# A graph layer's kernel restaged: edge weights counted by destination, and steps without edges finished in one instruction

### What does this kernel compute?

```python
h = jnp.maximum(_layernorm(x, axis=-1), 0.0)
seg = dst * r + edge_type
sums = jax.ops.segment_sum(h[src], seg, num_segments=n * r)
cnt = jax.ops.segment_sum(ones, seg, num_segments=n * r)
mean = (sums / jnp.maximum(cnt, 1.0)[:, None]).reshape(n, r, fin)
out = jnp.einsum('nri,rio->no', mean, W) + h @ W_root + bias
return x + jax.nn.relu(out)
```

### What does the change do?

The step kinds get a new first one, PRE, and other lengths: PRE 4, SORT 10, LINK 6, MSG 18, BRIDGE 4, AGG 25, ROOT 31. In PRE the rows go through (as one fp32 product) while VectorE works through the type lists between them. The sort permutes only the sources (108 columns instead of 224), and VectorE builds the lanes of every fourth batch of five. Edge tiles are worked in pairs, and a MSG step has six of them. Messages are stored without weights; the weights, counted from runs of equal destinations in tasks spread over the MSG steps, are multiplied into AGG's one-hot matrices. Rows are finished in place in a ring of nine buffers, and a buffer is loaded again once its store has landed. In a step without edges both pairs are finished by one VectorE instruction of 1024 elements over two PSUM banks. The rings of h and hT go from four to two.

```diff
-SLOTS = 4
-EDGE = 4
+XRING = 9
+MSLOTS, MTILES = 5, 6
+ASLOTS, ATILES = 4, 4
+PSLOTS = 4
...
-SPLIT = {SORT: (1,), MSG: (2, 5), BRIDGE: (0, 1), AGG: (0, 1, 2, 3, 4, 5), ROOT: (0, 1)}
-ORDERS = {MSG: ((None, 0), (None, 1), (0, None), (None, 2), (None, 3), (1, None)),
-          AGG: ((0, None), (None, 0), (None, 1), (1, None), (None, 2), (None, 3))}
+ORDER = {MSG: "EDEDE", AGG: "EDED"}
+SPLIT = {PRE: (), SORT: (1,), LINK: (0, 1), MSG: (0, 1), BRIDGE: (0, 1), AGG: (0, 1), ROOT: (0, 1)}
+PRE_STEPS, LINK_STEPS, BRIDGE_STEPS = 4, 6, 4
...
@@ SyncE @@
             def relay(st):
-                sp.wait_ge(x_out[st.slot], st.use(16, 16))
+                sp.wait_ge(x_out[st.xslot], st.x_landed)
                 sp.sem_inc(rows_out, 1)
+                if st.s + XRING < STEPS:
+                    load_x(st.s + XRING)
...
+            for st in pl.steps:
+                sp.wait_ge(fin_d, PAIRS * (st.s + 1))
...
+                sp.dma_start(node_rows(out, st), flat(xr[st.xslot])).then_inc(x_out[st.xslot], 16)
...
@@ GpSimd @@
             for b in range(BLOCKS):
-                wait(pool, s_perm, b - SORT_RING + 1)
-                nc.gpsimd.tensor_scalar(lanes[:, b % SORT_RING, :], iota_f[:, :], coll[:, b:b + 1], None,
-                                        ALU.is_equal).then_inc(s_lane, 1)
+                if not lanes_on_dve(b // BATCH):
+                    wait(pool, s_perm, b + 1 - RING)
+                    G.tensor_scalar(lanes[:, b % RING, :], iota_f[:, :], coll[:, b:b + 1], None,
+                                    ALU.is_equal).then_inc(s_lane, 1)
...
@@ VectorE @@
+            first_tasks = (take_types, rank_types, type_starts, places, own_places, take_sources, split_places, take_columns)
+            msg_tasks = {0: take_destinations, 1: destination_rows, 2: destination_columns, 3: same_rows,
+                         4: forward_runs, 5: backward_runs, 6: run_ends, 7: join_blocks, 8: forward_joined,
+                         9: backward_joined, 10: own_counts, 11: weights, 12: take_weights, 13: steps_needed}
...
             def one_hot_tiles(c):
+                for b in range(c * BATCH, (c + 1) * BATCH):
+                    wait(dve, s_perm, b + 1 - RING)
+                    if lanes_on_dve(c):
+                        V.tensor_scalar(lanes[:, b % RING, :], iota_f[:, :], coll[:, b:b + 1], None, ALU.is_equal)
+                    ins = V.tensor_scalar(tiles1[:, b % RING, :], iota_f[:, 0:TILES], colq[:, b:b + 1], cols_[:, b:b + 1],
+                                          ALU.is_equal, ALU.mult)
+                ins.then_inc(s_tile, 1)
...
             def select(st):
...
+                for k in range(ATILES):
+                    b = st.nth * ATILES + k
+                    ins = V.tensor_scalar(smat[st.nth % 2][:, k, :], smat[st.nth % 2][:, k, :], cold[:, b:b + 1],
+                                          wcol[:, b:b + 1], ALU.is_equal, ALU.mult)
...
             def finish(j):
...
                 elif st.kind == MSG:
-                    V.tensor_scalar(mbuf[u][:, edge, :], psO[v][:, 0, :],
-                                    wcol[:, bass.ds(st.nth(EDGE, edge), 1)], None, ALU.mult).then_inc(fin, 1)
+                    dve.wait_ge(prods, j.n + 1)
+                    V.tensor_copy(edge_x(st, j.pair), psO[:, v, :, :]).then_inc(fin_e, 1)
...
+            def finish_step(st):
+                v = st.jobs[0].n % PSLOTS
+                dve.wait_ge(prods, st.jobs[1].n + 1)
+                rows4 = flat(xr[st.xslot])
+                V.scalar_tensor_tensor(out=rows4, in0=psO[:, v:v + 2, :, :].rearrange("p v a f -> p (v a f)"), scalar=0.0,
+                                       in1=rows4, op0=ALU.max, op1=ALU.add).then_inc(fin_d, 2)
...
+                if st.kind == PRE:
+                    first_tasks[2 * st.nth]()
...
+                if far:
+                    bn(far, all_pairs(far))
+                split(pl.job(st.jobs[0].n + 1))
+                if st.kind == PRE:
+                    first_tasks[2 * st.nth + 1]()
...
+                if far:
+                    scales(far)
+                split(pl.job(st.jobs[1].n + 1))
+                finish_step(st)
...
@@ TensorE @@
             def permute(b):
...
-                MM(psR[:, 0:2 * TEVEN], lanes[:, b % SORT_RING, :],
-                   tiles2[:, b % SORT_RING, :, :].rearrange("p a q -> p (a q)"),
-                   start=(b == 0), stop=(b == BLOCKS - 1)).then_inc(s_perm, 1)
+                MM(psR[:, 0:TILES], lanes[:, b % RING, :], tiles1[:, b % RING, :],
+                   start=(b == 0), stop=(b == BLOCKS - 1)).then_inc(s_perm, 1)
...
+                if j.agg:
+                    join(j, 0)
+
+            def join(j, c):
+                st, b = j.step, j.tile + c
...
+                pe.wait_ge(carry, b + 1)
+                MM(psO[:, j.n % PSLOTS, c, :], smat[st.nth % 2][:, b % ATILES, :], gs[:, st.gm + b % ATILES, :],
+                   start=False, stop=True, skip_group_check=True).then_inc(joins, 1)
```

More of the change, by code:

```diff
@@ L24 @@
 SORT_BLOCKS = 10
-BATCH = SORT_BLOCKS // 2
-SORT, LINK, MSG, BRIDGE, AGG, ROOT = range(6)
+BATCH = 5
+RING = 2 * SORT_BLOCKS
+PRE, SORT, LINK, MSG, BRIDGE, AGG, ROOT = range(7)
 EDGES = (MSG, AGG)
-SPLIT = {SORT: (1,), MSG: (2, 5), BRIDGE: (0, 1), AGG: (0, 1, 2, 3, 4, 5), ROOT: (0, 1)}
-ORDERS = {MSG: ((None, 0), (None, 1), (0, None), (None, 2), (None, 3), (1, None)),
-          AGG: ((0, None), (None, 0), (None, 1), (1, None), (None, 2), (None, 3))}
-ROWS_ONLY = ((0, None), (1, None))
+ORDER = {MSG: "EDEDE", AGG: "EDED"}
+SPLIT = {PRE: (), SORT: (1,), LINK: (0, 1), MSG: (0, 1), BRIDGE: (0, 1), AGG: (0, 1), ROOT: (0, 1)}
+PRE_STEPS, LINK_STEPS, BRIDGE_STEPS = 4, 6, 4
+GTILES = 34
+AGG_X = (18, 22, 26, 0)
+AGG_M = (4, 8, 12, 30)
 def cdiv(a, b):
@@ L42, in wait, with __init__ @@
 def wait(eng, sem, value):
-    if not isinstance(value, int) or value > 0:
+    if value > 0:
         eng.wait_ge(sem, value)
+class Job:
+    def __init__(self, n, step, pair, dense, number, k, split):
+        self.n, self.step, self.pair, self.dense, self.split, self.k = n, step, pair, dense, split, k
+        self.d = number if dense else None
+        self.e = None if dense else number
+        self.agg = not dense and step.kind == AGG
+        self.tile = None if dense else step.nth * step.edge_tiles + 2 * pair
+class Step:
+    def __init__(self, plan, s):
+        self.s = s
+        self.kind = max(k for k in range(7) if plan.first[k] <= s)
+        self.nth = s - plan.first[self.kind]
+        self.xslot, self.x_landed = s % XRING, 16 * (s // XRING + 1)
+        self.edge_tiles = {MSG: MTILES, AGG: ATILES}.get(self.kind, 0)
+        self.tiles = DENSE + self.edge_tiles
+        ring = {MSG: MSLOTS, AGG: ASLOTS}.get(self.kind, 1)
+        self.slot, self.turn = self.nth % ring, self.nth // ring
+        self.gx = MTILES * self.slot if self.kind == MSG else AGG_X[self.slot]
+        self.gm = AGG_M[self.slot % ASLOTS]
 class Plan:
@@ L64, in __init__ @@
         self.first = [sum(lengths[:k]) for k in range(len(lengths) + 1)]
[L66 to L155, removed]
@@ L158, in run_steps @@
-def run_steps(plan, body):
-    for s in range(plan.STEPS):
-        body(Step(plan, s))
+        self.steps = [Step(self, s) for s in range(self.STEPS)]
+        self.jobs, dense, edges, split = [], 0, 0, 0
+        for st in self.steps:
+            st.jobs, count = [], [0, 0]
+            for c in ORDER.get(st.kind, "DD"):
+                is_dense = c == "D"
+                pair = count[is_dense]
+                count[is_dense] += 1
+                halves = pair in SPLIT[st.kind] if is_dense else st.kind == AGG
+                j = Job(len(self.jobs), st, pair, is_dense, dense if is_dense else edges, split, halves)
+                dense, edges, split = dense + is_dense, edges + (not is_dense), split + halves
+                st.jobs.append(j)
+                self.jobs.append(j)
@@ L164, in build, with step, job @@
+    def step(self, s):
+        return self.steps[s] if 0 <= s < self.STEPS else None
+    def job(self, n):
+        return self.jobs[n] if 0 <= n < len(self.jobs) else None
 def build(nc, x, src, dst, etype, W, W_root, bias, out):
@@ L170, in build @@
     BLOCK, BLOCKS, TILES, STEPS = pl.BLOCK, pl.BLOCKS, pl.TILES, pl.STEPS
-    MSG0, AGG0, ROOT0 = (pl.first[k] for k in (MSG, AGG, ROOT))
-    SORT_RING = 2 * SORT_BLOCKS
+    SORT0, LINK0, MSG0, BRIDGE0, AGG0, ROOT0 = (pl.first[k] for k in (SORT, LINK, MSG, BRIDGE, AGG, ROOT))
     COLS = TILES + BLOCKS
-    TEVEN = cdiv(TILES, PACK) * PACK
+    MSTEPS, ASTEPS = BRIDGE0 - MSG0, ROOT0 - AGG0
     LASTROW = N - pl.GROUP
     PAD = N + 10000
-    assert F == 2 * P and PAD + 1 < (1 << 16) and TILES <= P and BLOCKS <= P
+    FLAT = R * P
+    assert F == 2 * P and PAD + 1 < (1 << 16) and TILES <= P and BLOCKS <= P and R == 1 << TYPE_BITS
     ctx = ExitStack()
@@ L410, in body @@
                     sp.wait_ge(s_dsts, 16)
                     for t in range(2):
[L412 to L420 removed]
```

(226 more changed lines are left out.)

896 lines of the change are left out of this document (369 added, 527 removed).

### What does the profiler show before the change?

How to read it: one execution, slowest core, us unless ns; L and a number is a source line. 1 busy time by engine, 2 the same in 40 slices (tenths; PEclk the granted TensorE clock), 3 DMA queues, 4 the chain that set the end, 5 groups by cost and what they waited for, 6 DMA issues and landing times.

```text
span 801.0 us, 16960 instructions
## 1 busy us (share of the span) xinstructions
PE 736.5 (92%) x5231; PEld 682.9 (85%) x5231; DVE 662.3 (83%) x1406; ACT 541.3 (68%) x1203; POOL 488.2 (61%) x540
## 2 busy tenths in 40 slices
PE   0399999899999999999899999999999999999991
PEld 0299997789999999999789999999899999888890
DVE  4888978988888888877888888888888879888890
ACT  0244434678878887887667788777777787667670
POOL 5499976343443444443657777777777776666621
PEclk9999999999999999999999999999999999999996
DMA  5333446577777777797977777777777768999841
GB/s 206 133 97 114 124 140 224 178 250 244 234 269 235 243 267 230 252 234 251 324 222 230 234 238 237 234 236 235 231 229 227 230 206 271 301 293 311 281 167 73
DMA packets 68493, 178.93 MB, mean 223 GB/s; under 512 B 10589, under 2 KB 27128, under 8 KB 68406
## 3 DMA queue, kind: packets, MB, share of 16 engines
q1 hardware_dynamic: 48870, 126.05, 48.7%
q0 software_dynamic: 19536, 51.79, 20.8%
HBM read 100.82 MB, written 78.56 MB: 224 GB/s over the span
## 4 chain that ended last, share of the span: by engine, by line
PE 67%; DMA 15%; DVE 11%; issue 3%; ACT 1%; SPq 1%; POOL 1%; DVEq 0%; POOLq 0%; ACTq 0%
PE psO L1057 23%; PE psT L1019 12%; PE psO L1061 10%; DMA out_dram<-xout 10%; PE psO L1071 8%; PE psR L976 5%; PE psO L1076 5%; PE psO L1042 3%; DVE xout L873 3%; DMA smat<-dsts 3%; DVE raw L635 2%; DVE hT_b L855 1%; DMA xg<-in_x_dram,gidx 1%; PE psO L1065 1%; ACT h L551 1%
## 5 line engine op out<-in xcount | busy, mean ns | idle before, releaser
L481 POOL DMA_INDIRECT xg<-in_x_dram,gidx x208 | 197.5, 949 | 184.5 <-DVE xout L873 106.8
L551 ACT ACTIVATE h<-xin,nmean,rstd 128x256 f32<-128x256 f32 x392 | 212.3, 590 | 47.7 <-DVE nmean L646 45.3
L1019 PE MATMUL psT<-ident,h 128*128 128x128 f32 x1200 | 197.7, 273 | 2.0 <-ACT h L551 1.1
L561 ACT ACTIVATE hT_a<-psT 128x512 fp32r<-128x512 f32 (+1 forms) x278 | 142.3, 512 | 68.2 <-PE psT L1019 64.9
L873 DVE SCALAR_TENSOR_TENSOR xout<-psO,xin 128x512 f32<-128x512 f32 x196 | 134.7, 687 | 55.7 <-PE psO L1057 38.9
L1019 PEld LDWEIGHTS psT<-ident,h 128*128 128x128 f32 x1200 | 149.8, 141 | 25.4 <-ACT h L551 1.8
L855 DVE TENSOR_TENSOR hT_b<-psT,hT_a 128x512 fp32r<-128x512 f32 (+1 forms) x278 | 162.9, 586 | 5.5 <-ACT hT_a L561 5.1
L1057 PE MATMUL psO<-wr_a,hT_a 128*128 128x256 f32 x712 | 147.1, 329 | 0.0
L521 POOL DMA_INDIRECT out_dram<-orow,oidx x99 | 97.8, 988 | 64.9 <-issue 39.6
L635 DVE BATCH_NORM_STATS2 raw<-xin 128x6 f32<-128x512 f32 x196 | 132.6, 696 | 0.0
L546 ACT ACTIVATE h<-xg,nmean,rstd 128x256 f32<-128x256 f32 x208 | 122.9, 591 | 4.5 <-DVE nmean L646 4.5
(11 more groups left out here) (184 smaller groups left out, 904.1 us busy)
## 6 DMA issues: line engine op xcount, KB each, us to landing
xin<-in_x_dram SPq DMA_DIRECT2D x98, 512.0 KB, 4.6
out_dram<-xout SPq DMA_DIRECT2D x98, 512.0 KB, 5.5
msgs<-mbuf SPq DMA_DIRECT2D x27, 512.0 KB, 6.6
smat<-dsts SPq DMA_DIRECT2D x25, 256.0 KB, 5.4
xg<-in_x_dram,gidx POOLq DMA_INDIRECT x208, 4.5
w_sb<-in_L_gnn_W_dram SPq DMA_DIRECT2D x2, 1024.0 KB, 13.3
mbuf<-msgs,midx POOLq DMA_INDIRECT x100, 5.5
out_dram<-orow,oidx POOLq DMA_INDIRECT x99
```

The lines of the kernel that those rows point to most:

```text
L481: nc.gpsimd.indirect_dma_start(out=xg[st.slot][:, k, :], out_offset=None, in_=x[:, :], in_offset=bass.IndirectOffsetOnAxis(ap=gidx[:, c:c ...
L551: ins = nc.scalar.activation(h[v][:, c, :], xin[st.xslot][:, t, :], ACT.Relu, scale=rstd[u][:, t:t + 1], bias=nmean[u][:, t:t + 1])
L561: nc.scalar.activation(into[v][:, 0:n, :], psT[v % 2][:, 0:n, :], ACT.Copy).then_inc(hT_ready, 1)
L1019: ins = nc.tensor.transpose(psT[v % 2][:, t * KC + k, :], h[v][:, t, k * P:(k + 1) * P], ident[:, :])
```

### How long did it take before?

| what | value |
|---|---|
| median of 3 runs | 804.0 us |
| profiled execution, time and span | 802.79 us, 801.0 us |
| PE busy | 736.5 us (92%) |
| VectorE (DVE) busy | 662.3 us (83%) |
| ScalarE (ACT) busy | 541.3 us (68%) |
| GpSimd (POOL) busy | 488.2 us (61%) |
| DMA | 178.93 MB, 223 GB/s on average |
| granted TensorE clock, mean of the span | 0.989 |

### Faster or slower?

Faster: a run takes 5.0% less time than it did.

The kernel after takes 763.94 us (median of four runs, 761.59 to 764.7); the ratio to the kernel before is 0.9496, with a 95% interval of 0.9451 to 0.9541. The profiled executions have spans of 801.0 and 759.8 us, 41.2 us apart.

What follows compares the result with a forecast made beforehand. The prediction took TensorE to bound most of the kernel, with a large idle stretch at the start. Its terms summed as 804 - 12 - 15 - 8 - 3 + 4 = 770; it forecast 768 us, range 748 to 790 us.

Steps and rivals of the forecast that it cites:

- The start, forecast 12 us: Before the first sort matmul: four steps of rows done, worth about 17 us, sort starting near 42 us; net gain 12 us.
- SORT, forecast 15 us: In the sort: narrower permutes and a quarter of GpSimd's lanes moved give 6.8 us a step instead of 8.3, 15 us.
- ROOT, forecast 8 us: In ROOT: the ring of nine removes the wait for two output buffers, 0.3 us a step, 8 us.
- The forecast's doubt: In ROOT: the DMA is already 0.90 busy, so only 0.3 us a step was counted on.
- The merged finish, forecast as hidden: VectorE's finish: saves only an instruction's overhead, two of 687 ns becoming one of about 1.3 us, hidden behind TensorE.
- MSG, forecast at a loss of 4 us: In MSG: matmul work is kept, but the tasks on VectorE may cost 4 us.
- The way to the other side: VectorE delays TensorE about 1 us in each of 55 steps without edges, 2 us per MSG task: near 815 us; slower 0.06.
- LINK, forecast 3 us: In LINK: the serial counting leaves TensorE's path, a gain of 3 us.
- That TensorE works without gaps in MSG and AGG: In the kernel before: TensorE works without gaps through SORT, MSG and AGG, and nearly so in ROOT; no size given.

### Why was the prediction right?

The main cause of the gain of 41 us (span 801.0 to 759.8 us) lies before and in the sort: TensorE works on rows while the edge lists are prepared, and the sort's matmuls stream half the columns, beside a GpSimd that was at its limit there before and no longer is. The stretch up to the end of SORT holds 34.4 of the 41.1 us that the stages give at equal numbers of steps: 17.6 before the first sort matmul and 16.8 in SORT. Putting the lists ahead of all rows again cost 10.1 us, and doubling the 108 columns of the permutes cost 14.7. ROOT gave 10.6 us more, and MSG took 9.0 back.

The forecast was 768 us (its terms add up to 770, and it gives no reason for the other 2), the measured time 763.94. It was right in its mechanism at the start and in SORT. That it came so close is partly luck: the start, SORT, ROOT and LINK together gave 11.5 us more than forecast, and MSG lost 5.0 more.

- *The start, forecast 12 us, came to 17.6.* The forecast let VectorE, with list work between the rows, take 7.5 us for each of the four PRE steps, and the sort begin near 42 us. VectorE did set the pace, as said, but at 6.2 to 6.8 us a step, and the sort began at 35.79 us. The lists had become shorter too: with nothing between them they were ready at 24.7 us, while before the first of eight transposes came at 30.65 us and the first sort matmul at 36.75. That this shorter list work accounts for the 7.5 us that the overlap does not is an argument from these two chains; no run separated it.
- *SORT, forecast 15 us, came to 16.8.* The forecast counted on both the narrower permutes and the lanes taken from GpSimd. With each permute widened to 216 columns, and the lanes left as they are after the change, SORT went back from 6.56 to 8.0 us a step with TensorE busy 20.00 of 20 us and GpSimd 9.87. So undoing the columns alone costs 14.3 us. That the columns alone would have gained as much does not follow: before, ten lane builds of 845 ns on average are 8.45 us a step (an estimate from these two numbers), more than the 6.56. After, a build takes 616 ns and a quarter of them are on VectorE; ten of those would be 6.2 us (an estimate). Lanes all on GpSimd, at either price, were not tried.
- *ROOT, forecast 8 us, came to 10.6, and the reason given is only one of two.* The forecast gave it to the ring of nine alone, which does suffice, and missed that the merged finish, said to save only an instruction's overhead, suffices too. With two output buffers put back and one finish kept, ROOT stayed at 4.21 us a step, and with two finishes put back in the ring of nine at 4.18; both put back brought 4.59 and 142.3 us. Before, an output buffer was taken at the first pair's finish and its store issued after the second's, and landing (6.6 to 6.9 us) plus the 2.6 us from first finish to next issue was longer than two steps of TensorE, 8.34 us. One finish at the step's end shortens the hold, and the ring takes the wait away: either suffices. The order of issue may be a third way: with two buffers each store stands 0.38 us behind a load, while the ring issues the store first and it landed in 4.3 us; 4.3 + 2.6 = 6.9 us (an estimate) would fit into 8.34. This was not tried. The forecast's doubt, that a DMA already 0.90 busy would hold the gain back, was not needed, since ROOT ran with 0.95 at 332 GB/s and TensorE busy 20.00 of 20 us.
- *The merged finish, forecast as hidden.* Right: with two finishes in the ring of nine the ratio to the kernel before was 0.9499, against 0.9496 with one. The 0.15 us saved in each of 55 steps (2 x 684 - 1224 ns) is VectorE's slack.
- *MSG, forecast at a loss of 4 us, lost 9.0.* The term was mis-sized: the counting tasks alone cost 11.5 us (MSG 202.0 us with them, 190.6 without). The forecast looked for TensorE waits at the splits and finishes on VectorE. The wait came through ScalarE instead: the task delayed the last statistics, the square root waited up to 3.7 us for them, and an evacuation that had all its own inputs stood behind it in ScalarE's order. The Trainium skill, "PSUM — Partial Sum Buffer", section "Engine vs sequencer instructions", says that the queues of ScalarE, VectorE and GpSimd are strictly first in, first out; the trace agrees, with the evacuation starting 0.21 us after the square root that waited 3.62 us.
- *The way to the other side,* near 815 us, had VectorE stall TensorE by about 1 us in all 55 steps without edges and by 2 us at every counting task. These numbers do not give 815: 55 us and, for 14 tasks, 28 us on top of the forecast's own 770 are some 850. TensorE's busy time in ROOT (129.05 of 130.80 us) leaves no room for the first there; in LINK it did happen, with five waits for VectorE's split of 4.7 us in all over six steps. Of the second, eight waits of up to 1.8 us came, 9.8 us in all.
- *LINK, forecast 3 us, gave 4.5*, and AGG and BRIDGE together gave 0.3, as forecast. The forecast took the serial counting off TensorE's path; but before, TensorE was busy 23.06 of LINK's 27.00 us, and the chain of waits ran through VectorE. Two other things changed there too: LINK's rows now go through as three products of split operands, and before, the granted clock stood at 0.50 (1.2 GHz, the lower of its two levels) from 142.4 to 145.8 us, after TensorE had waited 1.95 us up to 141.38; the product that ran then took 3.21 us in place of 1.89. No run separated the three. That TensorE works without gaps in MSG and AGG, for which the prediction shows no row, holds nearly: it was busy 229.61 of 230.58 us and 250.46 of 253.76.

### What carries over to other kernels?

A serial preparation on VectorE costs least between steps whose TensorE work does not need it; of 17.6 us gained at the start 10.1 were such overlap, though VectorE itself set the pace there. Where two engines are both at their limit, undoing the relief of one shows that it was needed, not that it was enough: here the sort's columns cost 14.3 us to undo, beside a GpSimd that had been full as well. When a buffer cycle (hold, store, landing) is just longer than the work of its period, shortening the hold and adding buffers are substitutes: undo each alone and both together before crediting one, and look at what is issued ahead of the store. Before putting an extra task into an engine's order, follow what its next result feeds on other engines; here it was a square root ahead of an unrelated evacuation, and 11.5 us.

### What did the runs show of the hardware?

A lane build on GpSimd (128x128, fp32) took 845 ns on average before and 616 after, though the instruction is the same. The lines of it, by line, before and then after (minimum, median and maximum in ns):

```profile
L474 POOL TENSOR_SCALAR lanes<-iota_f,coll x100: 591/597/1419, 32.4 to 114.4; 128x128 f32<-128x128 f32 x100
```

```profile
L402 POOL TENSOR_SCALAR lanes<-iota_f,coll x75: 596/601/705, 33.9 to 85.6; 128x128 f32<-128x128 f32 x75
```

The medians are nearly equal, and only before were there builds of up to 1419 ns. At that time VectorE made the sort's operands with 60 instructions over two tensors of 560 elements in SBUF (728 to 790 ns each on average, by line); after, with instructions of one tensor and per-partition scalars (350 ns). One of the three lines of them:

```profile
L748 DVE TENSOR_TENSOR tiles<-tiles,cols_ 128x560 f32<-128x560 f32 x20 | 15.6, 778 | 0.0
```

By the start and end times in the trace before, 31 of the 100 builds took more than 700 ns, 1396 on average, and every one of them overlaps one of the 60. Of the other 69 builds 42 overlap none, and they took 597 on average, as did the 27 that do overlap one. The Trainium skill, "SBUF — State Buffer", section "SBUF: two separate sides", says that a VectorE instruction with two inputs in SBUF and a GpSimd instruction that reads SBUF lock each other out for a whole instruction. The overlaps fit it; no run changed these instructions alone.

One VectorE finish over two PSUM banks (1024 elements) took 1224 ns, against 684 for one bank. A store of 512 KB landed in 6.5 us (median) in ROOT with two output buffers and in 4.3 us with the ring of nine, at the same step of 4.2 us:

```profile
out_dram<-xout SPq DMA_DIRECT2D x31, 512.0 KB, 6.5
```

```profile
out_dram<-xr SPq DMA_DIRECT2D x31, 512.0 KB, 4.3
```

The buffers are not the only difference: with two of them a load of 512 KB is issued 0.38 us ahead of each store, and with the ring 0.45 us or more behind it.
